# Moving weight folding, turning and statistics between engines in a two-layer kernel with a prefix scan

## What was changed

- The rows of pieces 2 and 3 of the first half are turned by DMA transposes on SP's queue (`turn1`); TensorE transposes and ScalarE copies of them are dropped.
- The statistics of piece 2 are taken by ScalarE (`stats_act`), as those of piece 3 already were.
- The projection weights come in another layout, are scaled by ScalarE (`scale_wp`, 8 blocks of 128x512) and turned by 8 DMA transposes (`turn_wp`); VectorE's `fold_scale` is dropped.
- `w123` lies over the first weights, not over `ws`; the second load of piece 2 lies over `ws`. The third weights come in four loads, each after two jobs of `fold1`.
- The bias is split by VectorE at the start instead of GpSimd.
- Each two-step product of the scan is split into a multiplying and an adding part with a wait on that part alone, and other work is placed between some of them.
- The orders of TensorE, ScalarE, SP and of the loads are rewritten: `fold1` and `fold2` are spread between the jobs of pieces 1 to 3.

```diff
-            for jt in range(4):
-                e.dma_start(out=xs[:, SLOT1[1], jt, :], ...)
+            load_first(1, 0)
+            for i in (0, 2, 1):
+                load_ws(i)
+            for jt in (1, 2, 3):
+                load_first(1, jt)
+            load_ws(3)
             load_w1(0)
-            load_w1(1)
             load_w2(0)
             load_first(2)
+            load_w1(1)
...
+            def turn1(q, jt):
+                wait_full(e, "m", q - 2, 1, 1)
+                e.wait_ge(xn_ready, 4 * q + jt - 3)
+                e.dma_start_transpose(
+                    out=xnT[:, q % 2, :, 128 * jt:128 * (jt + 1)],
+                    in_=xn1[:, jt, :]).then_inc(tr1[jt], 16)
+            def turn_wp(i):
+                e.wait_ge(wp_scaled, i + 1)
+                if i == 0:
+                    for jt in range(4):
+                        e.wait_ge(tr1[jt], 32)
+                e.dma_start_transpose(out=wpb[:, :, 128 * i:128 * (i + 1)],
+                                      in_=scaled(i)).then_inc(wp_turned, 16)
...
+            for jt in range(4):
+                turn1(2, jt)
+            load_wp()
+            for jt in (0, 1, 2):
+                turn1(3, jt)
             load_second(0)
-            e.wait_ge(wp_folded, 1)
+            turn1(3, 3)
+            for i in range(8):
+                turn_wp(i)
             load_second(1)
             load_second(2)
...
-                if job == 0:
+                if job == 0 and q >= 2:
+                    for jt in range(4):
+                        e.wait_ge(tr1[jt], 16 * (q - 1))
...
+            def scale_wp(i):
+                ...
+                e.activation(scaled(i), wpn[:, i, :], AF.Copy,
+                             scale=scalec[:, i:i + 1]).then_inc(wp_scaled, 1)
...
             def stats_in(q, lo, hi):
-                if q < 3:
+                if q < 2:
...
-            def fold_scale(i):
-                ...
-                ins = e.tensor_tensor(wpb[:, i, :], wpx[:, i, :], scaleb, OP.mult)
...
-                e.wait_ge(v_step, k)
-                step(e.tensor_tensor(dst, dst, t, OP.add))
+            def up_add(q, l):
+                dst, _, _, t = operands(*tree(q, l))
+                e.wait_ge(v_step, done["mul", q, l])
+                done["up", q, l] = step(e.tensor_tensor(dst, dst, t, OP.add))
```

TensorE's new order around the middle:

```diff
+            scan_in(3, 0, 0)
+            fold2(1)
+            scan_in(3, 0, 1)
+            fold2(2)
+            scan_in(3, 1, 0)
+            fold2(3)
+            scan_in(3, 1, 1)
-            for cb in range(0, 5):
-                fold2(cb)
             proj(0, 0)
+            fold2(4)
```

More of the change, by code:

```diff
@@ L148, in build_nc @@
         turned = sem("tile_turned")
+        tr1 = [sem(f"turned_first{jt}") for jt in range(4)]
         x_in = [[sem(f"x_in{q}_{jt}") for jt in range(4)] for q in range(2)]
@@ L156, in build_nc @@
         w2_in = [sem(f"w2_in{i}") for i in range(4)]
-        w3_in = [sem(f"w3_in{i}") for i in range(2)]
+        w3_in = [sem(f"w3_in{i}") for i in range(4)]
         wpx_in, scale_in = sem("wpx_in"), sem("scale_in")
-        wp_folded = sem("wp_folded")
+        wp_scaled, wp_turned = sem("wp_scaled"), sem("wp_turned")
         mv_ready = sem("mv_ready")
@@ L218, in store @@
[L218 to L222, removed]
-            for jt in range(4):
[L225 to L232, removed]
+                if q == 0:
+                    e.wait_ge(xn_ready, 12)
+                elif q == 1:
+                    e.wait_ge(wp_turned, 128)
+                else:
+                    wait_full(e, "m", 3, 1, 1)
+                e.dma_start(out=(xs[:, SLOT2[q]] if q < 2 else xthird).rearrange(
+                    "p (par jj) d -> p par jj d", par=2), in_=x_v[q]).then_inc(x2_in[q], 16)
@@ new lines, in turn, with store @@
+            def turn(q, jt):
+                n = 4 * q + jt
+                if q < 2:
+                    wait_full(e, "m", q + 2, 1, 1)
+                else:
+                    wait_full(e, "f", q - 2, jt)
+                e.wait_ge(xn2_ready, n + 1)
+                e.dma_start_transpose(
+                    out=xnT[:, q % 2, :, 128 * jt:128 * (jt + 1)],
+                    in_=xn[:, ring(n), :]).then_inc(tr[ring(n)], 16)
+            def store(q, jt):
+                e.wait_ge(y_ready, 4 * q + jt + 1)
+                e.dma_start(out=y_v[q, :, jt // 2, jt % 2, :],
+                            in_=xslot(q, jt)).then_inc(y_out[q], 16)
@@ L238, in sync_program @@
[L238 to L244, removed]
+            for jt in range(4):
+                turn(0, jt)
+            turn(1, 0)
+            store(0, 0)
+            turn(1, 1)
+            turn(1, 2)
+            store(0, 1)
+            store(0, 2)
+            turn(1, 3)
+            store(0, 3)
+            turn(2, 0)
+            store(1, 0)
+            turn(2, 1)
+            turn(2, 2)
@@ L245, in sync_program @@
+            store(1, 1)
+            turn(2, 3)
+            store(1, 2)
+            store(1, 3)
+            store(2, 0)
+            store(2, 1)
+            turn(3, 0)
+            store(2, 2)
+            turn(3, 1)
+            store(2, 3)
+            turn(3, 2)
+            store(3, 0)
+            turn(3, 3)
+            for jt in (1, 2, 3):
+                store(3, jt)
             for q in range(NQ):
@@ L259, in load_w2, with load_w3, load_first @@
                 e.dma_start(out=w2[:, 2 * i:2 * i + 2], in_=w2_d[:, 2 * i:2 * i + 2]).then_inc(w2_in[i], 16)
-            def load_first(q):
+            def load_w3(i):
+                wait_full(e, "f1", 2 * i + 1)
+                e.dma_start(out=w3[:, 2 * i:2 * i + 2, :],
+                            in_=w3_d[:, 2 * i:2 * i + 2, :]).then_inc(w3_in[i], 16)
+            def load_first(q, *jt):
+                if q == 1:
+                    e.dma_start(out=xs[:, SLOT1[q], jt[0], :],
+                                in_=x_v[q, :, jt[0] // 2, jt[0] % 2, :]).then_inc(x_in[q][jt[0]], 16)
+                    return
                 if q == 2:
-                    for jt in range(4):
-                        e.wait_ge(xn0_ready[jt], 1)
+                    for k in range(4):
+                        e.wait_ge(xn0_ready[k], 1)
                 else:
@@ L269, in load_first, with load_last, rstd2 @@
                             in_=x_v[q]).then_inc(x_in[q][0], 16)
[L271 to L283, removed]
-            e.wait_ge(x_in[0][1], 16)
[L287 to L291, removed]
+            def load_last():
+                e.wait_ge(scan_done, 3)
+                e.dma_start(out=xlast.rearrange("p (par jj) d -> p par jj d", par=2),
+                            in_=x_v[3]).then_inc(x2_in[3], 16)
+            def rstd2(n):
+                e.wait_ge(sq2_ready, n + 1)
+                e.tensor_scalar(ve[:, n:n + 1], ss[:, n:n + 1], 1.0 / D, EPS_LN,
+                                OP.mult, OP.add).then_inc(v2_ready, 1)
+                e.wait_ge(v2_ready, n + 1)
+                e.tensor_tensor(r2[:, n:n + 1], ve[:, n:n + 1], mhalf[:, :],
+                                OP.pow).then_inc(r2_ready, 1)
+            e.wait_ge(x_in[0][1], 16)
+            load_first(1, 0)
+            for i in (0, 2, 1):
+                load_ws(i)
+            for jt in (1, 2, 3):
+                load_first(1, jt)
+            load_ws(3)
             load_w1(0)
-            load_w1(1)
             load_w2(0)
             load_first(2)
+            load_w1(1)
             load_w2(1)
@@ L299, in pool_program @@
             load_w2(3)
[L300 to L315, removed]
+            for i in range(4):
+                load_w3(i)
+            for n in (0, 1, 2):
+                rstd2(n)
+            load_last()
+            for n in range(3, 16):
+                rstd2(n)
         def tensor_program(e):
@@ L342, in scan_in @@
                     e.wait_ge(ws_in[job], 16)
-                if job == 0:
+                if job == 0 and q >= 2:
+                    for jt in range(4):
+                        e.wait_ge(tr1[jt], 16 * (q - 1))
+                elif job == 0:
                     wait_read(e, "t", q, 0)
@@ L351, in scan_in @@
                 mm.then_inc(sem_full("m", q, h, ep), 1)
[L353 to L358, removed]
             def fold1(eb):
@@ L376, in fold2 @@
                 if cb == 0:
-                    e.wait_ge(w3_in[0], 16)
-                    e.wait_ge(w3_in[1], 16)
+                    for i in range(4):
+                        e.wait_ge(w3_in[i], 16)
                     for eb in range(8):
@@ L424, in tensor_program @@
             e.wait_ge(id_in, 16)
-            for jt in range(0, 4):
+            for jt in range(4):
                 turn(0, jt)
@@ L654, in scalar_program @@
             apply1(1, 3)
+            inverse(0, 1)
             turned_out(1, 2)
             turned_out(1, 3)
+            stats_act(2, 0)
+            stats_act(2, 1)
+            m_out(1, 0, 0)
+            stats_act(2, 2)
+            m_out(1, 0, 1)
+            stats_act(2, 3)
```

(306 more changed lines are left out.)

306 lines of the change are left out of this document (141 added, 165 removed), and 22 rows, old and new, of the table order.

## The computation

```python
# layer 0, first half: x is (8, 2048, 1024), k = 256
z = layernorm(x)
M = (rms_norm(z) @ W_m.T).reshape(B, T, k, 2, 2)
M = M / maximum(sqrt(sum(square(M), (-2, -1), keepdims=True)), 1e-6)
S = parallel_prefix_matmul(M)          # S[t] = M[t] @ ... @ M[0], over T
h = (S @ v_vec).reshape(B, T, 2 * k)
x = x + z + out_scale * (h @ W_proj.T)
# second half
z = layernorm(x)
x = x + tanh(z @ weight @ aux_weight1 @ aux_weight2 + bias)
```

## Where the time went without the edit

| | us |
|---|---|
| median of 3 runs (lowest, highest) | 282.14 (280.4, 284.55) |
| profiled execution: its own time | 283.41 |
| profiled execution: span of the slowest core (core 3) | 281.9 |
| TensorE busy, matmuls | 221.9 (79%) |
| VectorE busy | 207.9 (74%) |
| ScalarE busy | 168.6 (60%) |
| GpSimd busy | 42.3 (15%) |

### One profiled run, no edit

How to read it: one execution, slowest core, us unless ns; L and a number is a source line. 1 busy time by engine, 2 the same in 40 slices (tenths; PEclk the granted TensorE clock), 3 DMA queues, 4 the chain that set the end, 5 groups by cost and what they waited for, 6 DMA issues and landing times.

```text
span 281.9 us, 3608 instructions; the slowest of 8 cores (271.4 to 281.9 us)
## 1 busy us (share of the span) xinstructions
PE 221.9 (79%) x1056; PEld 102.1 (36%) x1056; DVE 207.9 (74%) x329; ACT 168.6 (60%) x241; POOL 42.3 (15%) x64
## 2 busy tenths in 40 slices
PE   0059922499997789926999999999896799997980
PEld 0043402244453334413444444444342244443430
DVE  0660569999888999889999888899998269653221
ACT  2182557614499998993574447686586135878420
POOL 1370000592000010000000011123331103112000
PEclk9999995589999999975999999999999599999996
DMA  5899999999600008997300079512309940298397
GB/s 67 244 136 177 221 163 172 227 256 255 180 1 0 0 1 226 237 177 195 139 0 2 0 214 295 165 38 42 70 3 300 355 88 1 41 221 211 80 305 266
DMA packets 25850, 40.66 MB, mean 144 GB/s; under 512 B 17891, under 2 KB 17891, under 8 KB 25190
## 3 DMA queue, kind: packets, MB, share of 16 engines
q1 hardware_dynamic: 21648, 23.60, 30.8%
q0 software_dynamic: 3888, 16.78, 28.7%
q10 hardware_dynamic: 294, 0.05, 0.1%
HBM read 36.22 MB, written 8.39 MB: 158 GB/s over the span
## 4 chain that ended last, share of the span: by engine, by line
DVE 30%; PE 27%; DMA 18%; issue 14%; ACT 4%; POOL 2%; SPq 1%; DVEq 1%; ACTq 0%; POOLq 0%
DMA xs<-x 12%; PE ps L383 10%; PE ps L418 8%; DVE tmp L850 6%; DMA xnT<-xn 6%; PE ps L348 6%; DVE ab L848 3%; PE ps L398 3%; DVE P L848 2%; DVE tmp L895 2%; DVE sq L819 2%; DVE P L854 2%; DVE tmp L911 2%; DVE ab L854 1%; ACT bt L622 1%
## 5 line engine op out<-in xcount | busy, mean ns | idle before, releaser
L418 PE MATMUL ps<-w,xnT 128*128 128x512 bf16 x256 | 60.4, 391 | 6.1 <-DMA xnT<-xn 6.1
L348 PE MATMUL ps<-xnT,ws 128*128 128x512 bf16 x256 | 59.5, 393 | 4.8 <-ACT xnT L540 4.8
L334 PE MATMUL ps<-ident_sb,xn 128*128 128x128 bf16 x128 | 13.6, 271 | 35.5 <-ACT xn L520 34.9
L418 PEld LDWEIGHTS ps<-w,xnT 128*128 128x128 bf16 x256 | 25.5, 100 | 38.8 <-issue 10.6
L348 PEld LDWEIGHTS ps<-xnT,ws 128*128 128x128 bf16 x256 | 25.5, 101 | 37.0 <-issue 9.8
L369 PE MATMUL ps<-w,w 128*128 128x512 bf16 x128 | 30.2, 394 | 4.2 <-DMA w<-w_ffn 2.2
L398 PE MATMUL ps<-wpb,hT 128*128 128x512 bf16 x128 | 29.9, 379 | 0.0
L383 PE MATMUL ps<-w,w 128*128 128x512 bf16 x128 | 28.3, 379 | 0.0
L552 ACT ACTIVATE ab<-ps 128x1024 f32<-128x1024 f32 x16 | 16.3, 1021 | 19.8 <-PE ps L348 12.5
L622 ACT ACTIVATE bt<-ps 128x1024 f32<-128x1024 f32 x16 | 16.3, 1016 | 19.4 <-PE ps L418 19.4
L311 POOL TENSOR_SCALAR ve<-ss 128x1 f32<-128x1 f32 x16 | 6.4, 403 | 133.5 <-ACT xn L594 133.5
(11 more groups left out here) (78 smaller groups left out, 309.1 us busy)
## 6 DMA issues: line engine op xcount, KB each, us to landing
xs<-x SPq DMA_DIRECT2D x3, 2048.0 KB, 11.2
y<-xs SPq DMA_DIRECT2D x12, 512.0 KB, 5.3
xs<-x POOLq DMA_DIRECT2D x2, 2048.0 KB, 32.3
xs<-x SPq DMA_DIRECT2D x4, 512.0 KB, 10.2
ws<-w_scan POOLq DMA_DIRECT2D x4, 512.0 KB, 11.9
xs<-x POOLq DMA_DIRECT2D x4, 512.0 KB, 19.5
w<-w_ffn1t POOLq DMA_DIRECT2D x2, 1024.0 KB, 32.6
w<-w_ffn POOLq DMA_DIRECT2D x4, 512.0 KB, 41.1
```

The lines of the kernel that those rows point to most:

```text
L334: mm = e.transpose(out[:, 128 * g:128 * (g + 1)], xn1[:, jt, 128 * g:128 * (g + 1)], ident[:, :])
L348: mm = e.matmul(pair("m", q, h, ep)[:, 512 * e2:512 * (e2 + 1)], ws[:, job, e2, g, :], xnT[:, q % 2, g, :], start=(g == 0), stop=(g == 7))
L418: mm = e.matmul(pair("f", q, jt)[:, 512 * c:512 * (c + 1)], xnT[:, q % 2, g, 128 * jt:128 * (jt + 1)], w123[:, g, 512 * c:512 * (c + 1)], ...
```

## A guess before measuring

The prediction took VectorE to bound the kernel from the second piece's statistics to the last scan. 10.4 us off its list and 5 us of gaps gave 15: 282 - 15 + 2 (ScalarE) = 269, with better load order 267 us, range 257 to 279.

## Measured

Faster: a run takes 5.8% less time than it did.

The changed kernel took 266.84 us (median of 4 runs, 265.1 to 297.23) against 282.92 us; the ratio is 0.9418, with a 95% interval of 0.9314 to 0.9522. The forecast was 267 us.

A forecast was written before the change was run, and what follows sets the result against it.

The forecast's parts named there:

- VectorE for the limit from the second piece's statistics to the last scan: Second piece's statistics to last scan: VectorE, busy 73.98 of 80 us, sets the end as long as TensorE keeps up.
- 10.4 us leave VectorE's list and move the end: VectorE's list: third piece's statistics, 5.5 us, and projection weights' scaling, 4.9 us, leave it, moving the end.
- 5 us to gaps recovered by dividing the products: VectorE's gaps, some 15 us from 40 to 240 us: splitting products with other work between recovers about a third, 5 us.
- priced the split bias at nothing: Start of the kernel: the bias split comes to VectorE where it idles 23.1 us for inputs, so it costs nothing.
- about 14 us of weight product leave TensorE's full stretch: TensorE after the scan's matrices: four of eight second weight product jobs move among those, so TensorE should allow the gain.
- The feared way to a slower time: SP's single queue: sixteen more transposes among loads may arrive late and hold up VectorE, about 290 us; slower 0.09.
- The 2 us charged for ScalarE's new work: ScalarE, busy 23.37 of 25 us from 100 to 125: statistics and scaling, less dropped copies, take 2 us off the gain.
- the 2 us given to the order of the first loads: First loads: an order better by a megabyte for the second piece brings the forecast from 269 to 267 us.

## Afterwards

### Why the prediction was right in its number and wrong in most of its reasons

The main cause: TensorE's last stretch of work, the same products in both kernels (the scan matrices of the last piece, the second weight product, all projections and all last products), starts 5.3 us earlier (124.89 instead of 130.15 us) and takes 135.3 instead of 143.6 us, with fewer and shorter breaks; after it the end follows in 5.5 instead of 8.1 us. On the slowest cores that is the whole of the 16.2 us between the spans; in the median over the cores the earlier start is 9.9 us and the shorter stretch 5.3 us. Which parts of the change do it was measured by putting each back into the changed kernel (266.4 us): the statistics of the third piece about 7 us (274.05 with the scaling also back, 267.09 with the scaling alone; the statistics alone were not run), the bias split on GpSimd 5.5 us (271.9), the weight product behind the last scan matrices 4.2 us (270.6), the late last load 1 us (267.4), the scaling 0.7 us (267.1), undivided products nothing (266.1). They sum to some 18 us, over 16, and are not independent; by the ratios to the kernel before each comes out 1 to 3 us higher. The turning of two pieces by DMA and the new order of the first loads were never put back, so what they give is open.

- The prediction took VectorE for the limit from the second piece's statistics to the last scan: this step failed. VectorE was busy over 90% of that part, and of the chain that ended the kernel before it holds about 65 us up to 130.15 us, where TensorE's last stretch starts; behind that point it holds about 19 us and TensorE 77 us. The scaling put back on VectorE in the changed kernel, 4.9 us of work behind the start of that stretch, moved the time by 0.7 us and TensorE's last product not at all; VectorE's stretch for the scan beside it grew by 1.0 us, the rest went into its waits. And the kernel before, with the bias split and the last load moved, gained nothing that shows in the time from 10.4 us taken off VectorE's list (272.4 after 272.6 us). A busy share near full was read as the limit, without asking whether TensorE's remaining work, started where it started, would end any sooner.
- It let 10.4 us leave VectorE's list and move the end: the size was near for the pair (7.6 us), but all of it is the statistics (5.5 us in the sum, about 7 us measured) and next to none the scaling. The statistics stand in VectorE's list ahead of a step that ScalarE's norming of the third piece's rows waits for, so they do delay TensorE, before its last stretch: with the scaling alone back on VectorE TensorE waits 1.79 us for the turned rows, with the statistics back too 8.29 us, and its products begin 6.4 us later.
- It gave 5 us to gaps recovered by dividing the products: failed; undivided the kernel took 266.1 us, no longer than divided.
- It priced the split bias at nothing: right that VectorE has room for it at the start, wrong as a sum, because what GpSimd stopped doing was left out. Its split had stretched five products of VectorE from 1.22 us to 1.87 to 3.15 us, 6.5 us in all; back on GpSimd it costs 5.5 us. The Trainium skill, "SBUF — State Buffer", section "Who interferes with whom", says that a VectorE instruction with two inputs from SBUF contends with a GpSimd instruction that reads SBUF. The trace agrees: these products have two such inputs and 1.22 us became 2.96 us beside a GpSimd subtraction.
- It let about 14 us of weight product leave TensorE's full stretch: failed as a sum. The work stays in TensorE's last stretch in either order; its new place is worth 4.2 us because it fills a wait of 12.01 us for the turned rows of the last piece, which came with their turning by DMA (the kernel before, turning them on TensorE, waited 2.47, 3.01 and 2.19 us there).
- Not named at all: the last 2 MB load. In the kernel before it was issued 0.5 us ahead of a turn that then took 10.78 us, TensorE idled 4.64 us, its next 16 products took 6.19 instead of 3.62 us, and VectorE waited 7.2 us. With that load earlier (and the bias moved) the kernel before falls to 272.6 us, and TensorE's work after the last scan matrices from 125.1 to 119.4 us. The Trainium skill, "DMA: Bandwidth & Descriptors", section "Issuing engines are not separate DMA queues", says that transfers issued by any engine run on the same 16 DMA engines and interleave. The trace agrees: the load came from GpSimd, the turn from SP, and the turn took 10.78 us where the median is 3.1 us.
- The feared way to a slower time, turns that come late in SP's single list, is real: a turn issued 0.9 us behind a 2 MB load took 11.65 us, and the 12.01 us wait shows as soon as nothing fills it. In the changed kernel most of it was filled.

So 267 us was luck: two sums that brought little or nothing (the scaling 4.9 and the gaps 5 us) stood in for what was left out or priced at nothing (the bias 5.5 us and the breaks in TensorE's stretch before). The 2 us charged for ScalarE's new work and the 2 us given to the order of the first loads were not measured by themselves.

### What to carry to other kernels

Before pricing what leaves a busy engine, take the engine that ends the kernel, add up the work it has left from its last full stretch, and look for when that stretch starts and where it breaks: a job moved elsewhere is worth only what it does to those. Look at one instruction's duration where two engines overlap, not only at busy sums: the same product at 1.22 and 3.15 us points to what the move of the *other* engine's work is worth. A large load issued just ahead of a small transfer that someone waits for can cost more than its own place in a list (the wait of 4.64 us here; 1 us in the changed kernel, where other work covered it); issue it where the next turn has slack, or put work that needs neither in front of the wait.

### What the runs showed of the hardware that was not expected

A DMA turn of 128 x 1024 bf16 landed in 3.1 us (median) and in 10.78 us when a 2 MB load from another engine's queue was issued 0.5 us ahead of it. GpSimd's subtractions and casts in SBUF stretched VectorE's products up to 2.6 times (3.15 against 1.22 us). A wait of 4.64 us on TensorE cost more than itself: the stretch of 6 us after it shows a mean granted clock of 0.56, near the lower of the two levels (1.2 GHz), where the stretch ahead shows full clock.

```profile
204.00:209.00 5.00, 5.00 (x24) 2.29 (x25) 4.79 (x9) 3.81 (x8) 1.52 (x5) 1.00 0.03 6
220.40:226.40 6.00, 5.97 (x16) 2.19 (x17) 0.30 (x1) 1.22 (x2) 0.74 (x2) 0.56 1.06 376
```

These are two stretches of the kernel before (busy us by engine, clock, DMA share, GB/s); the second also shows the DMA engines full at 376 GB/s.
